# Dealing the experts' tiles to 32 pairs of gather chunks in place of 28

### Which function is being tuned?

```python
def layer(x, src, dst, ...):                       # x: 6250 x 256, 100000 edges
    xn = _layernorm(x)
    x = x + gat(xn, src, dst) + linear_attention(xn)
    y = _layernorm(x)
    h = (y @ W_gat)                                 # router: a graph attention over 131072 edges and self loops
    alpha = segment_softmax(leaky_relu(a_src[src] + a_dst[dst], 0.2), dst)
    agg = segment_sum(h[src] * alpha, dst) + b_gat
    scores = mean_over_heads(_layernorm(agg) * ln_gamma + ln_beta)
    g = softmax_of_top2(scores)                     # 4 experts
    for ei in range(4):
        hh = gelu(y @ W1[ei] + b1[ei])              # 256 -> 512
        x = x + g[ei] * (hh @ W2[ei] + b2[ei])      # 512 -> 256
    return x
```

### What was edited?

The stage's steps become 32, one for each pair. An expert's 49 tiles are dealt to eight steps: seven of six tiles and one of seven. The hidden buffers keep room for seven tiles; a step of six works on 384 columns per first-layer matmul and Gelu in place of 448. The counts that the engines wait for follow. The loops without tiles (`rest`) go, and the last step has no chunk of a next pair left to run beside it. Cut to its core:

```diff
@@ ffn_and_experts @@
-        blocks = NT // B
+        SIX, MOST = 6, 7
+        blocks = pairs // EXPERTS
-        assert blocks * EXPERTS <= pairs
+        assert blocks * EXPERTS == pairs and SIX * (blocks - 1) + MOST == NT
...
+            def tiles_of(b):
+                return MOST if isinstance(b, int) and b == blocks - 1 else SIX
+            def out_base(b, e):
+                return b * SIX + e * NT
...
                 def step(b, e, q):                                       # sync
-                    edge.sp_store(sp, q * 2 + 2, 0)
-                    edge.sp_store(sp, q * 2 + 3, 1)
-                    sp.wait_ge(out_used, q * B + B)
-                    sp.dma_start(by_tile[:, bass.ds(b * B, B), e, :], yrow[:, :, :]).then_inc(y_out, 16)
+                    if not last_step(q):
+                        edge.sp_store(sp, q * 2 + 2, 0)
+                        edge.sp_store(sp, q * 2 + 3, 1)
+                    count = tiles_of(b)
+                    sp.wait_ge(out_used, out_base(b, e) + count)
+                    sp.dma_start(by_tile[:, bass.ds(b * SIX, count), e, :], yrow[:, 0:count, :]).then_inc(y_out, 16)
...
                     elif not first_step(q):                              # tensor, second_layer
-                        pe.wait_ge(out_used, q * B + (t + 5 - B if t + 4 < B else t + 1 - B))
+                        former = MOST if isinstance(b, int) and b == 0 else SIX
+                        pe.wait_ge(out_used, out_base(b, e) + (t + 5 - former if t + 4 < former else t + 1 - former))
...
                 def step(b, e, q):                                       # vector
-                    chunk(q * 2 + 2, q + 1, 0)
+                    if not last_step(q):
+                        chunk(q * 2 + 2, q + 1, 0)
                     if not first_step(q):
                         dve.wait_ge(y_out, q * 16)
-                    take(e, q, range(0, 3))
-                    chunk(q * 2 + 3, q + 1, 1)
-                    take(e, q, range(3, B))
-                def rest(i):
-                    chunk(i * 2, i, 0)
-                    chunk(i * 2 + 1, i, 1)
+                    take(b, e, range(0, 3))
+                    if not last_step(q):
+                        chunk(q * 2 + 3, q + 1, 1)
+                    take(b, e, range(3, tiles_of(b)))
...
```

More of the change, by code:

```diff
@@ L1990, in ffn_and_experts @@
         FT = HIDDEN // P
-        B = FFN_BLOCK
-        HALF = B * P // 2
-        blocks = NT // B
+        SIX, MOST = 6, 7
         EH = FT * 2
         pairs = FFN.chunks // 2
-        assert blocks * EXPERTS <= pairs
+        blocks = pairs // EXPERTS
+        assert blocks * EXPERTS == pairs and SIX * (blocks - 1) + MOST == NT
         with ExitStack() as here:
@@ L2000, in ffn_and_experts @@
             b1, b2 = self.sb(here, "b1", [P, EXPERTS, FT]), self.sb(here, "b2", [P, EXPERTS, D])
-            hid_even = self.sb(here, "hid", [P, FT, B * P])
+            hid_even = self.sb(here, "hid", [P, FT, MOST * P])
             yrow = self.found[:, :].rearrange("p (t d) -> p t d", d=D)
@@ L2008, in ffn_and_experts @@
             begun = self.starts_parts(FFN, here, po[:, 3, 0:P], po[:, 3, P:2 * P])
-            hid = (hid_even, begun.room[:, 0:FT * B * P].rearrange("p (f n) -> p f n", f=FT))
+            hid = (hid_even, begun.room[:, 0:FT * MOST * P].rearrange("p (f n) -> p f n", f=FT))
             by_tile = self.y_dram.rearrange("(t p) e d -> p t e d", p=P)
@@ L2015, in first_step, with last_step, walk @@
                 return isinstance(q, int) and q == 0
[L2017 to L2023, removed]
+            def last_step(q):
+                return isinstance(q, int) and q == pairs - 1
+            def tiles_of(b):
+                return MOST if isinstance(b, int) and b == blocks - 1 else SIX
+            def out_base(b, e):
+                return b * SIX + e * NT
+            def walk(eng, step):
+                for e in range(EXPERTS):
+                    if e == 0:
+                        step(0, 0, 0)
+                    with eng.Fori(1 if e == 0 else 0, blocks - 1) as b:
                         step(b, e, b + e * blocks)
-                with eng.Fori(blocks * EXPERTS + 1, pairs) as i:
-                    rest(i)
+                    step(blocks - 1, e, blocks - 1 + e * blocks)
             def walk_by_two(eng, step):
                 for e in range(EXPERTS):
-                    for b in range(2 if e == 0 else 0):
-                        step(b, e, b, b % 2)
-                    with eng.Fori(1 if e == 0 else 0, blocks // 2) as n:
+                    ahead = 3 if e == 0 else 1
+                    for b in range(ahead):
+                        step(b, e, b + e * blocks, b % 2)
+                    with eng.Fori(ahead // 2, (blocks - 3) // 2) as n:
                         for half in range(2):
-                            step(n * 2 + half, e, n * 2 + (half + e * blocks), (half + e) % 2)
-                    step(blocks - 1, e, blocks - 1 + e * blocks, (blocks - 1 + e) % 2)
+                            step(n * 2 + (1 + half), e, n * 2 + (1 + half + e * blocks), (1 + half) % 2)
+                    for b in range(blocks - 3, blocks):
+                        step(b, e, b + e * blocks, b % 2)
             @block.gpsimd
@@ L2058, in step @@
                 def step(b, e, q):
-                    edge.sp_store(sp, q * 2 + 2, 0)
-                    edge.sp_store(sp, q * 2 + 3, 1)
-                    sp.wait_ge(out_used, q * B + B)
-                    sp.dma_start(by_tile[:, bass.ds(b * B, B), e, :], yrow[:, :, :]).then_inc(y_out, 16)
-                def rest(i):
-                    edge.sp_store(sp, i * 2, 0)
-                    edge.sp_store(sp, i * 2 + 1, 1)
-                walk(sp, step, rest)
+                    if not last_step(q):
[4 more added lines that the diff above has]
+                    sp.dma_start(by_tile[:, bass.ds(b * SIX, count), e, :], yrow[:, 0:count, :]).then_inc(y_out, 16)
+                walk(sp, step)
                 edge.sp_end(sp)
@@ L2077, in first_layer @@
                     f, half = n // 2, n % 2
+                    wide = tiles_of(b) * (P // 2)
                     if not (first_step(q) and n < 4):
@@ L2080, in first_layer, with second_layer @@
                     for k in range(2):
-                        mm = pe.matmul(ph[:, n % 4, 0:HALF], w1[:, e, k, f * P:(f + 1) * P],
-                                       xt_all[:, k, bass.ds(b * (B * P) + half * HALF, HALF)],
+                        mm = pe.matmul(ph[:, n % 4, 0:wide], w1[:, e, k, f * P:(f + 1) * P],
+                                       xt_all[:, k, bass.ds(b * (SIX * P) + half * wide, wide)],
                                        start=(k == 0), stop=(k == 1))
                     mm.then_inc(hid_made, 1)
-                def second_layer(e, q, s, t):
+                def second_layer(b, e, q, s, t):
                     slot = t % 4
                     if t >= 4:
-                        pe.wait_ge(out_used, q * B + (t - 3))
+                        pe.wait_ge(out_used, out_base(b, e) + (t - 3))
                     elif not first_step(q):
-                        pe.wait_ge(out_used, q * B + (t + 5 - B if t + 4 < B else t + 1 - B))
+                        former = MOST if isinstance(b, int) and b == 0 else SIX
+                        pe.wait_ge(out_used, out_base(b, e) + (t + 5 - former if t + 4 < former else t + 1 - former))
                     for f in range(FT):
@@ L2103, in step @@
                         first_layer(*ahead, q + 1, n)
-                    for t in range(B):
-                        second_layer(e, q, s, t)
+                    for t in range(tiles_of(b)):
+                        second_layer(b, e, q, s, t)
                         if more and 1 <= t < 5:
@@ L2130, in step @@
                     if not (isinstance(q, int) and q < 2):
-                        act.wait_ge(out_made, (q - 1) * B)
+                        former = MOST if isinstance(b, int) and b == 0 else SIX
+                        act.wait_ge(out_made, out_base(b, e) - former)
                     for n in range(EH):
@@ L2134, in step @@
                         act.wait_ge(hid_made, q * EH + (n + 1))
-                        act.activation(hid[s][:, f, half * HALF:(half + 1) * HALF], ph[:, n % 4, 0:HALF],
+                        act.activation(hid[s][:, f, half * wide:(half + 1) * wide], ph[:, n % 4, 0:wide],
                                        ACT.Gelu, bias=b1[:, e, f:f + 1]).then_inc(hid_ready, 1)
                     chunk(q * 2 + 1, q, 1)
-                def rest(i):
-                    chunk(i * 2, i, 0)
-                    chunk(i * 2 + 1, i, 1)
                 walk_by_two(act, step)
-                with act.Fori(blocks * EXPERTS, pairs) as i:
-                    rest(i)
             @block.vector
@@ L2156, in _, with take @@
                 dve.wait_ge(w_loaded, 16 * EXPERTS * (3 + FT))
-                def take(e, q, tiles):
+                def take(b, e, tiles):
```

(13 more changed lines are left out.)

### What did one profiled run look like?

How to read it: one execution, slowest core, us unless ns; L and a number is a source line. 1 busy time by engine, 2 the same in 40 slices (tenths; PEclk the granted TensorE clock), 3 DMA queues, 4 the chain that set the end, 5 groups by cost and what they waited for, 6 DMA issues and landing times. The chain is left out here.

```text
span 3175.2 us, 24159 instructions
## 1 busy us (share of the span) xinstructions
PE 1318.7 (42%) x4490; PEld 885.8 (28%) x4490; DVE 1819.8 (57%) x3756; ACT 1335.7 (42%) x3418; POOL 2187.1 (69%) x2136
## 2 busy tenths in 40 slices
PE   2657701222222222212515665666666656560023
PEld 1533400111111111102503443444444434340012
DVE  7878899999999999975823221222122212221247
ACT  1522257777777777752403332222233323221112
POOL 0565657777777777767667777777777777777660
PEclk8878855555555555555557777878887877785557
DMA  4513646666666666656431212222222122221176
GB/s 128 186 55 76 194 138 220 230 218 220 230 214 235 211 230 219 221 185 187 129 97 29 41 29 39 41 41 39 41 41 41 27 41 41 41 38 29 17 245 249
DMA packets 227607, 391.62 MB, mean 123 GB/s; under 512 B 53315, under 2 KB 184050, under 8 KB 220112
## 3 DMA queue, kind: packets, MB, share of 16 engines
q1 hardware_dynamic: 137556, 258.07, 22.9%
q0 software_dynamic: 80880, 124.27, 18.3%
q10 hardware_dynamic: 9100, 8.50, 0.8%
HBM read 201.15 MB, written 189.55 MB: 123 GB/s over the span
## 5 line engine op out<-in xcount | busy, mean ns | idle before, releaser
L1217 POOL DMA_INDIRECT stage_got<-ffn_rows,stage_idx x1024 | 1043.2, 1019 | 327.0 <-issue 322.9
L1217 POOL DMA_INDIRECT edges_got<-gnn_rows,edges_idx x728 | 726.5, 998 | 241.0 <-issue 220.4
L2081 PE MATMUL stage_ph<-ffn_xt_all,stage_w 128*128 (+1 forms) x896 | 409.6, 600 | 508.9 <-ACT stage_hid L2135 225.7
L1296 DVE TENSOR_TENSOR_SCAN stage_y<-stage_decays,stage_y 128x960 f32<-128x960 f32 (+2 forms) x288 | 526.9, 1878 | 12.6 <-ACT stage_decays L1263 12.6
L1235 DVE TENSOR_TENSOR stage_chunk_parts<-stage_got,edges_ffn_ed_edge 128x64 f32<-128x64 f32 x64 | 18.1, 283 | 734.8 <-DMA stage_got<-ffn_rows,stage_idx 734.6
L1318 ACT ACTIVATE stage_rows<-stage_y 128x896 f32<-128x896 f32 x224 | 375.2, 1831 | 0.0
L2081 PEld LDWEIGHTS stage_ph<-ffn_xt_all,stage_w 128*128 128x128 f32 x896 | 183.4, 209 | 656.4 <-ACT stage_start_parts L2135 220.0
L1257 ACT ACTIVATE stage_weights<-stage_chunk_parts 128x64 f32<-128x64 f32 (+1 forms) x120 | 29.0, 241 | 669.5 <-DVE stage_chunk_parts L1251 669.2
L1592 PE MATMUL stage_pm<-setup_ident,stage_mix_parts 128*128 128x128 f32 x98 | 32.4, 434 | 643.6 <-ACT stage_mix_parts L1618 630.3
L1273 DVE TENSOR_TENSOR stage_y<-edges_got,stage_weights 128x896 f32<-128x896 f32 x168 | 268.1, 1697 | 9.9 <-issue 9.5
L2161 DVE TENSOR_TENSOR search_found<-stage_po,stage_b 128x256 f32<-128x256 f32 x196 | 72.7, 419 | 229.5 <-PE stage_po L2093 217.6
(11 more groups left out here) (470 smaller groups left out, 2905.2 us busy)
## 6 DMA issues: line engine op xcount, KB each, us to landing
state_gnn<-stage_rows SPq DMA_DIRECT2D x56, 1848.0 KB, 7.4
y<-search_found SPq DMA_DIRECT2D x28, 896.0 KB, 4.3
tail_fin_y<-y SPq DMA_DIRECT2D x7, 3584.0 KB, 17.6
stage_got<-ffn_rows,stage_idx POOLq DMA_INDIRECT x1024, 2.5
edges_got<-gnn_rows,edges_idx POOLq DMA_INDIRECT x784, 3.0
state_ffn<-stage_rows SPq DMA_DIRECT2D x64, 192.0 KB, 1.9
mix_rows<-stage_mix_parts SPq DMA_DIRECT2D x49, 131.0 KB, 2.5
x_again_mix<-mix_rows SPq DMA_DIRECT2D x7, 917.0 KB, 6.1
```

Of the source, the lines that this page charges most:

```text
L1217: pool.indirect_dma_start(out=got[:, u, t, :], out_offset=None, in_=self.row_dram[g.name][:, :], in_offset=bass.IndirectOffsetOnAxis(ap=id ...
L1296: ins = dve.tensor_tensor_scan(some, r[s][:, 0:b - a, :].rearrange("p c t -> p (c t)"), some, 0.0, ALU.mult, ALU.add)
L2081: mm = pe.matmul(ph[:, n % 4, 0:HALF], w1[:, e, k, f * P:(f + 1) * P], xt_all[:, k, bass.ds(b * (B * P) + half * HALF, HALF)], start=(k == ...
```

### What were the times without the change?

| what | value |
|---|---|
| median of 3 runs (lowest to highest) | 3176.72 us (3175.15 to 3177.89) |
| the profiled execution: its time, its span | 3177.01 us, 3175.2 us |
| POOL (GpSimd) busy | 2187.1 us, 69% |
| DVE (VectorE) busy | 1819.8 us, 57% |
| ACT (ScalarE) busy | 1335.7 us, 42% |
| PE (TensorE) busy | 1318.7 us, 42% |
| stores of `y` | 28 of 896 KB |

### What happened to the run time?

Run time stayed within half a per cent, up by 0.46%.

The kernel got slower: 3192.11 us in the median of 8 runs (3189.34 to 3193.72) against 3177.49 us (3175.15 to 3178.92) for the kernel before in the same comparison, a ratio of 1.0046, 95% interval 1.0035 to 1.0057. That is 14.6 us. The profiled execution took 3191.49 us with a span of 3189.4 us, 14.2 us more than before.

A forecast was written before the change was run, and what follows sets the result against it. The prediction took GpSimd's gathers as the bound and counted zero there; the stage's end 11 us later plus half of 2.7 us for half clock gave 12 us, so 3188.5 us, 8 in 10 between 3181 and 3194.

The forecast's parts named there:

- one chain over the single row buffer: Stage end: former step's last takes to 3009.5, store landing 3014.3, three tiles to 3017.6, last store 3022.7; 11 us later.
- expert work hides behind GpSimd's gathers: Stretch of 1024 gathers: bound by GpSimd's issuing, 1.328 us apiece with expert work, 1.316 almost without; lighter steps gain zero.
- 12 ns more for each gather: Last eight chunks: expert work may cost their 128 gathers 1.5 us, about repaid by lighter steps elsewhere; counted zero.
- the other side: Gather stretch: six tiles a step soften expert traffic bursts, saving 14 us, about 3174 us; faster by over 0.2%: chance 0.05.
- the last step cannot pass the last gather: Stage end: the last step of seven tiles must follow the last gather, where before only the last chunk's rows did.
- the price of a tile: Last step's second layer: 0.91 us a tile, from a row of 3.62 us read as four tiles.
- the forecast's other terms: Stage end: former step's takes end near 3009.5, last take and release 0.6 us, last store and landing 4.5 us.
- the state rows' landing at 3011.8: Stage end before the change: about 3011.8, estimated from the next stage's start; the 11 us delay is counted from it.
- half a term of 2.7 us: Stage end: if TensorE runs the tail at half clock, three tiles cost 2.7 us more; half of that was counted.

### Why was the prediction right in its direction and short in its size?

The forecast was 12 us more (3188.5 us, 8 in 10 between 3181 and 3194): nothing for the stretch beside the gathers, and at its end one chain over the single row buffer, that is the former step's last takes, their store, the last three tiles, the last take and the last store. The kernel took 14.6 us more.

The main cause of the outcome: the last of 32 steps has no chunk left to hide behind. Its seven second-layer tiles are 14.83 us of TensorE that begin only once VectorE is through with the last chunk of edges and has emptied the former step's slots, and a store of 5.19 us follows. From the last chunk's first VectorE instruction to the next stage's first instruction, the tail, it took 8.6 us before and 25.9 us after. With those tiles left out it took 14.1 us, with one store more behind it than in the kernel before, and the kernel was 3.3 us above the kernel before, where with them it is 14.6 us above it.

**That expert work hides behind GpSimd's gathers, so that lighter steps bring nothing: right.** 835 gathers took 1109 us before and after, and from chunk 3 to chunk 63 the stage took 1275.6 and 1275.7 us, though TensorE was busy for 620 us in place of 697 in those windows of 1109 us. The forecast also weighed 12 ns more for each gather beside expert work, 1.5 us over the last eight chunks. That difference was read from 112 gathers in a window of 147.4 us, where one gather more or less is 12 ns apiece; from chunk start to chunk start it is not there. From chunk 58 to chunk 63, 80 gathers, the stage took 106.7 us before, with TensorE idle throughout, and 106.4 us after, with TensorE busy for 62 us of it.

**That the other side, a smoother flow of gathers worth 14 us, was unlikely: right.** The gather's mean pitch was 1.328 us before and after, and by those 80 gathers one beside expert work was no slower than one without, so this trace shows no excess for lighter steps to halve.

**That the last step cannot pass the last gather: right.** The kernel before, with its seven-tile steps merely moved to the last 28 pairs, took 15.6 us more than where they were. Position alone does it.

**That the one row buffer orders the end: wrong.** The prediction let four tiles fill their slots during the former store and paid for three tiles after it. With a row buffer of its own for the last step the end did not move: 25.80 us against 25.85. The store itself was timed well: the forecast had it land at 3014.3 us, and in the trace it lands at 3012.3, with the last chunk 2.0 us earlier. It does not bind: TensorE, whose first four tiles do not wait for it, is still at its second tile then and ends the seventh 9.9 us later.

**The step that failed is the price of a tile, "0.91 us (3.62 for four)": wrong by a factor of two.** The row of 3.62 us has 16 records, and I took them for 16 matmuls, four tiles. The trace keeps two records for each float32 matmul, so they were two tiles. The page of before shows it: two groups of 784 second-layer records for 196 takes are 8 records a tile, where the code has four matmuls.

```profile
L2161 DVE TENSOR_TENSOR search_found<-stage_po,stage_b 128x256 f32<-128x256 f32 x196 | 72.7, 419 | 229.5 <-PE stage_po L2093 217.6
...
L2093 PE MATMUL stage_po<-stage_w,stage_start_parts 128*128 128x256 f32 x784 | 192.4, 398 | 16.8 <-DVE search_found L2161 16.8
...
L2093 PE MATMUL stage_po<-stage_w,stage_hid 128*128 128x256 f32 x784 | 191.5, 396 | 0.0
```

At 1.00 clock a tile takes 1.73 us, as the spacing of the takes behind it says, so a record comes every 0.216 us. The Trainium skill's page "FP8 and Floating Point Precision" (section "TensorE Precision Notes") gives four passes through the array for a true FP32 matmul; the trace agrees, as two records at that spacing, 0.432 us for a matmul of 256 columns, are 1037 cycles of 2.4 GHz, four for each column. With 1.73 us the forecast's other terms would have given the sum: from the end of the former step's takes near 3009.5, seven tiles are 12.1 us, to 3021.6, which is later than three tiles behind the store and makes TensorE the chain; then 2.5 us for the clock counted in full, 0.6 for the last take and 4.5 for the store, to 3029.2, 17.4 us after the state rows' landing at 3011.8. The trace gives 17.2 us. (The forecast's own three tiles from 3014.7 end at 3017.4 and not 3017.6, which changes nothing.)

**That half a term of 2.7 us goes to the half clock: the full term was near, by luck, and halving it took 1.2 us too much off.** The forecast reached 2.7 us as three whole tiles of 0.91 us at half clock. In the profiled execution the clock was at 0.51 for the first 5.2 us behind an idle time of 4.73 us, which held 13 records, under two tiles of 1.73 us; 14.83 us in place of 12.32 us for the seven is 2.5 us. The tile's wrong price and the wrong share of tiles at half clock cancelled. The Trainium skill's page "TensorE: Matmul & The Clock Gate" (Part 1) has the idle array at 1.2 GHz and the busy one at 2.4 GHz; the trace agrees with both levels. Where TensorE went straight on, with the last step's first tiles in the first layer's PSUM banks, its tiles began 4.9 us earlier and took 12.3 us, 2.6 less, and the tail fell by the sum of the two, 7.5 us.

**Two errors that partly met, which is luck.** The tail grew by 17.2 us where 12 were counted, and about 3 us came back outside it in the profiled executions: the last chunk was 2.0 us earlier, and the stages behind were 1.0 us shorter. The median rose by 14.6 us. The forecast put all this at nothing, and without it the forecast would have been 5 us short in place of 2.6. Where the 3 us come from stays open. The start of the stage scatters by 4 us over the profiled executions, which could cover 1.4 of them. But all four kernels with steps of six rose by less in their medians than in their tails, by 2.1 to 3.7 us, while the kernel with seven-tile steps moved to the last pairs rose by 0.4 us more; so a part may belong to the steps of six, and no run separates it.

### What carries over to other kernels?

When one kind of work hides behind another, ask first what hides the last piece of it: slack at the end of the stage is not idle capacity to be filled but what keeps the hidden work off the path. A piece laid behind the last unit of the bound engine comes out into the open, here with its start behind everything that VectorE does first, with TensorE's clock down after the wait, and with its store. Much of it can be had back where the piece need not wait: with free PSUM banks for its first tiles the tail was 18.4 us in place of 25.9, though still 9.7 us longer than with no work there. And before a duration per unit is taken from a merged row, divide the row's count by a count that is known from the code: here 784 + 784 records for 196 tiles, eight and not four.

### What did the runs show of the hardware that was not expected?

- An idle time of TensorE of 3.06 us left its granted clock at 1.00, while 4.73 and 4.87 us were followed by 5.2 us at 0.51 and 0.52, in three otherwise alike places, each traced once (12.32 us against 14.83 and 14.77 us for the same 56 records).
- The trace has two records for one float32 matmul (1568 records for 784 matmuls of 256 columns), one every 0.216 us at a clock of 1.00.
- Two stores of 768 and 896 KB issued within 1.3 us landed after 4.1 and 5.8 us; far apart, in the kernel after, they took 4.0 and 4.1 us.
